# The first front projects head group 0 first, hands its norms to the next segment, and copies queries and keys in token halves on two queues

### What does this kernel compute?

```python
x = x + linear_attention(group_norm(x), w_qkv, gammas, betas)   # 8 batches of 32x32 tokens, 256 channels
t = to_tokens(x)                                                # (8, 1024, 256)
z = layer_norm(t)
q, k, v = split(z @ w_qkv.T)                                    # 8 heads of 32
t = t + softmax(q @ k.T / sqrt(32)) @ v @ w_agg.T + b_agg
t = t + expert_ffn(layer_norm(t))                               # sinkhorn gates, top 128 tokens of each expert
```

### Which lines change?

```diff
+def first_order():
+    steps = [x for x in order(False, True, False) if x[0] not in ("zT", "proj", "v", "square", "norms")]
+    ...
+    early = [*tail[:4], ("zT", 0, 0), ("zT", 1, 0), tail[4], ("proj", 0, 0), tail[5], ("proj", 1, 0), tail[6], tail[7],
+             ("zT", 0, 1), ("zT", 1, 1), ("copy_queries", 0), ("proj", 0, 1), ("proj", 1, 1), ("copy_queries", 1),
+             ("v", 0), ("v", 1), ("v", 2), ("v", 3),
+             ("proj", 2, 0), ("proj", 3, 0), ("proj", 2, 1), ("proj", 3, 1)]
+    squares = [x for j, h in ((2, 0), (3, 0), (2, 1), (3, 1), (0, 0), (1, 0), (0, 1), (1, 1))
+               for x in (("square", j, h), ("norms", j, h))]
+    return head + early, squares
...
+def copy_half(eng, env, tensor, half, copied):
+    hi, lo = env["hi"], env["lo"]
+    stack, j, parts = {"query": (env["query_stack"], 0, (hi, hi, lo)), "key": (env["key_stack"], 1, (hi, lo, hi))}[tensor]
+    tokens = slice(N // 2 * half, N // 2 * (half + 1))
+    for r in range(HG):
+        for quarter, part in enumerate(parts):
+            eng.dma_start(stack[DH * quarter:DH * (quarter + 1), r, tokens].bitcast(F32),
+                          part[DH * r:DH * (r + 1), j, tokens]).then_inc(copied, 16)
...
+HALF_DMAS = 3 * HG * 16
...
+    _, squares = first_order()
+    segments[0].deferred = squares
+    segments[1].chains = [(0.5, 16, squares, segments[0])]
...
                     for h in range(2):
                         for j in range(2):
                             await_read(sp, seg, "proj", j, h)
-                    copy_group(sp, env, 0)
+                        if seg.deferred:
+                            copy_half(sp, env, "key", h, s[f"first_keys_in{h}"])
+                    if not seg.deferred:
+                        copy_group(sp, env, 0)
...
-                if u % UNITS == 0:
-                    await_count(pe, "group_copied0", STACK_DMAS * (a + segments[0].has("front")) if all_fronts else 0)
+                if u == 0 and first_front:
+                    pe.wait_ge(s["first_keys_in0"], HALF_DMAS)
+                    pe.wait_ge(first_queries_in[0], HALF_DMAS)
+                elif u == T // 2 and first_front:
+                    pe.wait_ge(s["first_keys_in1"], HALF_DMAS)
+                elif u == NQB // 2 * T and first_front:
+                    pe.wait_ge(first_queries_in[1], HALF_DMAS)
+                elif u % UNITS == 0:
+                    await_copied(pe, a + segments[0].has("front") if all_fronts else 0)
...
+                elif kind == "copy_queries":
+                    h, = at
+                    pool.wait_ge(s["hi_ready"], projected(seg, 0, h))
+                    await_read(pool, seg, "proj", 0, h)
+                    copy_half(pool, env, "query", h, first_queries_in[h])
```

More of the change, by code:

```diff
@@ L114, in order @@
     return [x for x in steps if wanted[part.get(x[0], "front")]]
+def first_order():
+    steps = [x for x in order(False, True, False) if x[0] not in ("zT", "proj", "v", "square", "norms")]
+    rows = [steps.index(("front_rows", t)) for t in range(T)]
+    head, tail = steps[:rows[0]], [("front_rows", t) for t in range(T)]
+    assert steps[rows[0]:] == tail
+    early = [*tail[:4], ("zT", 0, 0), ("zT", 1, 0), tail[4], ("proj", 0, 0), tail[5], ("proj", 1, 0), tail[6], tail[7],
[5 more added lines that the diff above has]
+    return head + early, squares
 @dataclass(eq=False)
@@ L164 @@
         "head_stats": 0.28, "head_scale": 0.8, "sumv": 0.9, "dots": 3.5, "qT": 0.5, "lin": 1.1, "front_stats": 0.5,
-        "front_rows": 0.1, "zT": 0.9, "proj": 1.8, "v": 1.8, "square": 0, "norms": 0.5, "bound_rows": 0.5,
+        "front_rows": 0.1, "zT": 0.9, "proj": 1.8, "v": 1.8, "square": 0, "copy_queries": 0, "norms": 0.5, "bound_rows": 0.5,
         "bound": 0.3}
 BANKLESS = {"store_stats", "store_rows", "front_stats", "front_rows", "x_stats", "xn", "x_sum", "resid", "head_stats",
-            "head_scale", "square", "bound_rows", "col_scale", "row_sums", "row_scale", "top", "pick", "put"}
+            "head_scale", "square", "copy_queries", "bound_rows", "col_scale", "row_sums", "row_scale", "top", "pick", "put"}
 def bank_uses(slots):
@@ L410, in build_attention @@
     shared_ps = [ctx.enter_context(nc.psum_tensor(f"shared{i}", [P, BANK], F32)) for i in range(2)]
-    names = ("x_loaded group_copied0 group_copied1 v_copied1 max_row_in0 max_row_in1 tokens_out z_out0 z_out1 "
+    names = ("x_loaded first_keys_in0 first_keys_in1 group_copied0 group_copied1 v_copied1 max_row_in0 max_row_in1 tokens_out z_out0 z_out1 "
              "gates_in expert_w_in scaled topped chosen "
@@ L421, in build_attention @@
     assert nums == list(range(nums[0], nums[-1] + 1))
+    first_queries_in = [ctx.enter_context(nc.semaphore(f"first_queries_in{h}")) for h in range(2)]
     picked_in, scattered = ([[ctx.enter_context(nc.semaphore(f"{n}{again}_{i}")) for i in range(PICKED)]
@@ L566 @@
     earlier_front: object = None
+    projections: list = field(default_factory=list)
+    squares: list = field(default_factory=list)
+    deferred: list = field(default_factory=list)
     def has(self, part):
@@ L611, in merged @@
     placed = [(k + i / len(slot), 0, (seg, x)) for k, slot in enumerate(slots) for i, x in enumerate(slot)]
-    for n, (first, stop, steps) in enumerate(seg.chains):
-        placed += [(first + (stop - first) * i / len(steps), n + 1, (seg, x)) for i, x in enumerate(steps)]
+    for n, (first, stop, steps, *of) in enumerate(seg.chains):
+        placed += [(first + (stop - first) * i / len(steps), n + 1, (of[0] if of else seg, x))
+                   for i, x in enumerate(steps)]
     out = [[] for _ in slots]
@@ L630, in lay_out @@
         steps = order(seg.has("attend"), seg.has("front"), seg.has("store"))
+        if seg.deferred:
+            steps = sum(first_order(), [])
         if shifted_by_max:
@@ L634, in lay_out @@
             steps = [("bound_rows",), *steps, ("bound",)]
+        seg.projections, seg.squares = ([x[1:] for x in steps if x[0] == kind] for kind in ("proj", "square"))
+        steps = [x for x in steps if x not in seg.deferred]
         dealt = (PAIRS if seg.has("front") else PAIRS // 2) if seg.has("attend") else 1
@@ L672, in build_segments @@
         "chosen_f expert_w flip first_token_f tokens out_rows").split())
-    squared_order = [x[1:] for x in order(True, True, True) if x[0] == "square"]
     x_preloaded = int(first_x_loaded)
@@ L678, in build_segments @@
     added = T - 1 - DIRECT
+    first_front = next((seg for seg in segments if seg.deferred), None)
+    first_queries_in = env["first_queries_in"]
     last_front = next((seg for seg in reversed(segments) if seg.has("front")), None)
@@ L681, in build_segments, with await_copied, projected @@
     home = {x: seg for slot in plan for seg, x in slot.steps if routing}
+    def await_copied(eng, fronts):
+        if first_front and fronts:
+            for h in range(2):
+                eng.wait_ge(s[f"first_keys_in{h}"], HALF_DMAS)
+                eng.wait_ge(first_queries_in[h], HALF_DMAS)
+            fronts -= 1
+        await_count(eng, "group_copied0", STACK_DMAS * fronts)
+    def projected(seg, j, h):
+        return 8 * seg.fronts + seg.projections.index((j, h)) + 1
     def bank(seg, step):
@@ L734, in await_hi_free @@
     def await_hi_free(eng):
-        await_count(eng, "group_copied0", STACK_DMAS * all_fronts)
+        await_copied(eng, all_fronts)
     def scale_heads(eng, seg, quarter):
@@ L800, in _ @@
                             await_read(sp, seg, "proj", j, h)
-                    copy_group(sp, env, 0)
+                        if seg.deferred:
+                            copy_half(sp, env, "key", h, s[f"first_keys_in{h}"])
+                    if not seg.deferred:
+                        copy_group(sp, env, 0)
             await_count(sp, "x_loaded", 16 * (all_fronts - x_preloaded))
-            await_count(sp, "group_copied0", STACK_DMAS * all_fronts)
+            await_copied(sp, all_fronts)
             await_count(sp, "group_copied1", STACK_DMAS * all_attends)
@@ L947, in step @@
                 elif kind == "norms":
-                    n = squared_order.index(tuple(at))
-                    pe.wait_ge(s["norm_squared"], len(squared_order) * seg.fronts + n + 1)
+                    pe.wait_ge(s["norm_squared"], 8 * seg.fronts + seg.squares.index(tuple(at)) + 1)
                     last = product(ps[:, :], [(head_ones[:, :], norm_sq[:, :])])
@@ L1053, in step @@
                     if at[0] == 0:
-                        await_count(act, "group_copied0", STACK_DMAS * seg.fronts)
+                        await_copied(act, seg.fronts)
                         await_count(act, "group_copied1", STACK_DMAS * seg.groups)
@@ L1079, in step @@
                     j, h = at
-                    n = squared_order.index(tuple(at))
-                    act.wait_ge(s["hi_ready"], len(squared_order) * seg.fronts + 4 * h + j + 1)
+                    n = seg.squares.index(tuple(at))
```

(9 more changed lines are left out.)

### What did one profiled run look like?

The page is one execution under the profiler, slowest core; times in us unless marked ns, Lnnn a source line. Parts: engine busy times, 40 slices in busy tenths (PEclk is TensorE's granted clock), DMA queues, the critical chain, the costliest instruction groups (busy, mean ns, idle before and its releaser), DMA issues.

```text
span 1659.0 us, 27948 instructions
## 1 busy us (share of the span) xinstructions
PE 1390.6 (84%) x10311; PEld 923.7 (56%) x10311; DVE 1061.8 (64%) x2037; ACT 872.8 (53%) x1251; POOL 587.9 (35%) x1142
## 2 busy tenths in 40 slices
PE   5678899898989898989898999899988978976553
PEld 3445556556656656665656565656554655555432
DVE  3326776767675767585848585767678798645721
ACT  2336666666666566656665766566655555521100
POOL 1401520553034404341444134412442032455664
PEclk8889999999989999999999999999999988878777
DMA  2033004400440035003500260027000550243442
GB/s 70 26 91 75 1 26 106 125 13 26 92 138 13 27 77 153 13 27 72 158 14 6 68 182 14 1 58 197 14 2 1 117 166 11 83 148 112 128 144 71
DMA packets 66014, 119.07 MB, mean 72 GB/s; under 512 B 10321, under 2 KB 46162, under 8 KB 65874
## 3 DMA queue, kind: packets, MB, share of 16 engines
q1 hardware_dynamic: 56640, 92.04, 20.7%
q0 software_dynamic: 8192, 25.17, 4.9%
q10 hardware_dynamic: 1042, 0.01, 0.0%
HBM read 29.11 MB, written 33.55 MB: 38 GB/s over the span
## 4 chain that ended last, share of the span: by engine, by line
PE 51%; DVE 20%; issue 9%; POOL 8%; ACT 7%; SPq 2%; another core or an unknown queue 2%; DMA 0%; ACTq 0%; POOLq 0%; DVEq 0%
PE shared L873 29%; PE acc L851 8%; PE scores L829 8%; DVE prob_sum L1489 7%; PE shared L868 3%; DVE acc_sb L1474 3%; ACT probs L1123 2%; PE acc L861 2%; PE acc L848 1%; POOL out_dram L1228 1%; DVE bn L1249 1%; DVE best_i L1406 1%; POOL lo L743 1%; DVE work L1408 1%
## 5 line engine op out<-in xcount | busy, mean ns | idle before, releaser
L1123 ACT ACTIVATE probs<-scores 128x1024 f32<-128x1024 f32 x512 | 515.2, 1023 | 271.1 <-DVE prob_sum L1489 136.1
L1489 DVE TENSOR_TENSOR prob_sum<-prob_sum,probs 128x512 f32<-128x512 f32 x640 | 423.9, 722 | 0.0
L829 PE MATMUL scores<-query_stack,key_stack 96*128 96x256 f32 x2048 | 344.8, 308 | 44.7 <-ACT probs L1123 41.0
L829 PEld LDWEIGHTS scores<-query_stack,key_stack 96*128 96x128 f32 x2048 | 279.1, 196 | 123.2 <-ACT probs L1123 77.3
L851 PE MATMUL acc<-probs,v_all 128*32 128x256 f32 x4096 | 302.1, 402 | 0.4 <-issue 0.4
L1156 POOL TENSOR_TENSOR attn_T<-acc_sb 128x256 f32<-128x256 f32 x64 | 54.9, 858 | 546.8 <-DVE acc_sb L1474 537.0
L873 PE MATMUL shared<-w_sb,chan 128*128 128x512 f32 (+1 forms) x512 | 186.3, 500 | 5.0 <-DVE chan L1310 5.0
L851 PEld LDWEIGHTS acc<-probs,v_all 128*32 128x32 f32 x4096 | 117.2, 113 | 116.2 <-issue 43.8
L873 PE MATMUL shared<-chan,w1T 128*128 128x512 f32 x256 | 127.3, 622 | 8.8 <-DVE lo L1359 6.4
L1489 DVE TENSOR_TENSOR prob_sum<-probs 128x512 f32<-128x512 f32 x128 | 92.4, 762 | 56.6 <-PE acc L861 49.6
L873 PEld LDWEIGHTS shared<-w_sb,chan 128*128 128x128 f32 x512 | 91.1, 191 | 62.3 <-issue 56.0
(11 more groups left out here) (168 smaller groups left out, 2016.5 us busy)
## 6 DMA issues: line engine op xcount, KB each, us to landing
query_stack<-hi SPq DMA_DIRECT2D x128, 128.0 KB, 2.5
key_stack<-hi SPq DMA_DIRECT2D x128, 128.0 KB, 2.5
x_sb<-in_x_dram SPq DMA_DIRECT2D x8, 1024.0 KB, 5.6
key_stack<-lo SPq DMA_DIRECT2D x64, 128.0 KB, 2.5
query_stack<-lo SPq DMA_DIRECT2D x64, 128.0 KB, 2.4
out_dram<-resid SPq DMA_DIRECT2D x16, 512.0 KB
tokens_scratch<-resid SPq DMA_DIRECT2D x16, 512.0 KB
tokens_scratch<-rows SPq DMA_DIRECT2D x16, 512.0 KB, 3.3
```

The costliest lines, as they stand in the source:

```text
L829: last = pe.matmul(score_ps[u % 2][:, QB * r:QB * (r + 1)], key_stack[stack, HG * g + r, P * kt:P * (kt + 1)], query_stack[stack, HG * g + ...
L1123: act.activation(probs[:, u % PROBS, :], score_ps[u % 2][:, :], ACT.Exp, scale=DH ** -0.5) \
L1489: dve.tensor_tensor(total[:, part], probs[:, (u - 1) % PROBS, part] if kt == 1 else total[:, part], probs[:, u % PROBS, part], ALU.add).th ...
```

### How long did it take before?

| | before |
|---|---|
| median of three runs | 1663.41 us (1662.82 to 1664.5) |
| profiled execution, its own time | 1661.75 us |
| its span in the trace | 1659.0 us |
| PE busy | 1390.6 us (84%) |
| DVE busy | 1061.8 us (64%) |
| ACT busy | 872.8 us (53%) |
| POOL busy | 587.9 us (35%) |
| chain that ended last | PE 51%, DVE 20%, issue 9%, POOL 8%, ACT 7% |

### What was predicted before the run?

The prediction took the copy queue to bound segment 0 before and TensorE after: first scores 8.4 us earlier, less 4.2 us for norms in segment 1, net 4.2 us, giving 1659.2 us, with a range of 1655.8 to 1662.6.

### Did it help?

Change in run time: -0.49%.

| | before | after |
|---|---|---|
| median (20 runs each) | 1663.37 us (1656.24 to 1668.23) | 1655.62 us (1650.97 to 1660.66) |
| profiled execution, its own time | 1661.75 us | 1655.6 us |
| its span | 1659.0 us | 1653.2 us |
| PE busy | 1390.6 us | 1389.7 us |
| POOL busy | 587.9 us | 603.5 us |

The ratio is 0.9951, with a 95% interval of 0.9942 to 0.9961: 8.1 us faster (6.5 to 9.6, both as shares of 1663.37). The forecast was 1659.2 us with a range of 1655.8 to 1662.6, so the time lies 0.2 us under the range and the gain is nearly twice the 4.2 us forecast.

What follows compares the result with a forecast made beforehand.

Steps and rivals of the forecast that it cites:

- The copies were the bound, and afterwards TensorE would be: End of segment 0: bound by SyncE's 24 serial copies before, by TensorE after; first scores some 8.4 us earlier.
- Ten groups of matmuls, projections and values, at about 2.0 us each plus one us of waits, from 93 to 114 us: Segment 0 on TensorE: six projections and four values, with bank waits, run from near 93 to near 114 us.
- The 1.98 us: Segment 0 on TensorE: the price per projection or value group, given in the forecast as about 2.0 us.
- The us of waits: Segment 0 on TensorE: about one us of bank waits added to the ten projections and values.
- Moving eight norms costs about 4.2 us in segment 1: Segment 1: 4.0 us of matmuls, partly hidden by idle time, plus square and bank waits; about 4.2 us given back.
- Nothing else changes in segment 1: Segment 1: left unsaid; the forecast counted only the moved norms there, about 4.2 us given back.
- GpSimd's queue might be slow, over 2 us for an issue: Query copies: end near 118 us, first scores only 4.5 us earlier, time about 1663.3 us; no separate chance given.
- The rival in which idle time hides all the norms: Segment 1: idle time hides all eight norms, time near 1655.5 us; no separate chance given.

### Why was the prediction right in direction and too small in size?

The main cause of the outcome: the first scores start 11.54 us earlier, at 110.84 us where they started at 122.38, and segment 1 gives back only 3.0 of it. They start earlier because eight norms, with the bank waits that they bring, left the front, and because the copies no longer hold the scores back once it is short: with split copies and the norms left where they were the first scores came at 118.70 us, with the norms moved as well, and the old order, at 111.30. The kernel is 8.1 us faster (6.5 to 9.6).

- **The copies were the bound, and afterwards TensorE would be.** Right. Before, TensorE stood idle for 2.96 us until the last of 24 copies issued one after another had landed. After, the first scores follow the last projection without a wait. With the new order and moved norms but the old copies the first scores came at 116.64 us, behind a wait of 4.96 us for a copy, and the kernel was only 1.0 us faster (3.7 faster to 1.7 slower).
- **Ten groups of matmuls, projections and values, at about 2.0 us each plus one us of waits, from 93 to 114 us.** This is the step that failed. They ran from 93.89 to 110.84 us, 16.95 us where the sum had 21 (ten times 2.0 and one of waits), so the term was 4.1 us too large; it began 0.9 us later than forecast. The 1.98 us was the busy time of one group of projection matmuls standing alone. Two in a row took 3.67 us and four 7.06, so each further group adds only 1.7, and 0.3 of the 1.98 are counted once for the whole row. The us of waits did not come either. The gain at the first scores was forecast as 8.4 us and was 11.54.
- **Moving eight norms costs about 4.2 us in segment 1.** Right in size, and in part by luck: eight matmuls at 0.5 us are 4.0, and what idle time would hide and what waits for a square or a bank would add was guessed, not priced. With the norms of batch 0 left out, the stretch from the first scores to the fourth block's reciprocal was 87.25 us instead of 91.68, so they cost 4.4. In the whole time this does not show: that kernel was 9.2 us faster than the kernel before (5.5 to 12.8).
- **Nothing else changes in segment 1.** Unsaid, and wrong. Behind the lull before the first scores TensorE's granted clock had stood at 0.50 for about 6 us, and eight score matmuls took 2.08 us; they took 1.1 where the clock stood at 1.00. In the changed kernel the clock stays at 1.00 up to 170 us. Without the norms, and with no such dip up to 170 us either, the stretch to the fourth block's reciprocal was 1.4 us shorter than before the change, 87.25 against 88.64. That hides part of the norms' price: of the 4.4 us, 3.0 are seen. That the clock is the whole of the 1.4 is not shown. Nor is it a gain to rely on: with the copies alone split the stretch to the first reciprocal fell from 24.03 to 22.30 us, but the clock dipped later instead, and at the fourth reciprocal it was 88.49 against 88.64.
- **GpSimd's queue might be slow, over 2 us for an issue.** It did not happen: a half copy took it 0.50 us and SyncE 0.59, and the median from issue to landing was 2.5 us. The Trainium skill (DMA: Bandwidth & Descriptors, Issuing engines are not separate DMA queues) says that issuing on several engines saves only the time of the issue. The trace agrees: 24 half copies of queries and 24 of keys went out side by side, and what the second queue saves is the serial issue of 0.63 us each. Whether it is needed is not shown, as no run has the halves on SyncE's queue alone. By my estimate it is not: 24 half copies for half 0 from 91.76 us at 0.63 us each, and 2.6 to land, end near 109, ahead of the first scores at 110.84.

Net forecast 8.4 - 4.2 = 4.2 us; by positions 11.5 - 3.0 = 8.5 us against one profile of the kernel before and 6.8 against a second one. The rival in which idle time hides all the norms was put at 1655.5 us (its own sum, 1663.4 - 8.4, gives 1655.0). The measured 1655.62 lies beside it by chance: the norms were not hidden, and the first scores came 3.1 us earlier than that rival had them.

Two of the three parts make the gain. Split copies with the norms and the order left as they were gave 4.7 us (2.0 to 7.3), moved norms and the new order with whole copies 1.0 us (3.7 faster to 1.7 slower), and all three 8.1: the moved norms pay only with the split copies. The third part, the new order, is not needed: with split copies, moved norms and the old order the first scores came at 111.30 us although that front began 1.6 us later, and the kernel was 13.4 us faster (9.7 to 17.0) than the kernel before on its chip. Whether the old order is even better stays open, as the two were not timed side by side. The new order with the norms kept in the front gained nothing that could be measured (0.7 us, 3.0 faster to 1.7 slower): each norm took one of the two `shared` banks between two projections, a projection and its norm took 3.47 us, and the first scores came at 121.69. From the third projection to the first scores it was 27.41 us, against 16.95 in the changed kernel. So in a chain of projections a norm costs not its 0.50 us of matmul but about 1.3 us (10.46 / 8), and beside attention about 0.55 (4.4 / 8).

### What carries over to other kernels?

Price a run of matmuls that will stand back to back by start-to-start distances, not by the busy time of a group that stands alone. When a stretch of TensorE that ends in a wait is made seamless, look at the clock as well: read the granted clock behind the wait before the change, and after it over the whole block, since the dip can turn up at a later wait. A small step that is read only much later is dearest where two banks alternate between long steps, so look for its cost in the bank waits of its neighbours, and move it to a stretch whose neighbours are short.

### What did the runs show of the hardware?

- A plain copy of 64 KB took 0.50 us to issue on GpSimd's queue and 0.59 on SyncE's, with a median of 2.5 us from issue to landing over both. A whole copy of 128 KB also took SyncE 0.59, so halving the copies doubled the issues at the same price each.
- Before, TensorE did nothing from 119.42 to 122.38 us, and the granted clock stood at 0.50 from 122 to 128. In the second profile of that kernel a wait of 2.80 us was followed by 0.57 from 123 to 127. Waits of about this length did not always do it: 2.84 us up to 143.88 before the change and 3.52 us up to 132.49 in the changed kernel left the clock at 1.00, and with split copies alone the clock was at 0.50 behind 2.85 us up to 138.47.
- With the norms kept between the projections the clock fell to about 0.50 from 124 to 130 us, though no wait ahead of it was over 1.26 us. What decides it stays open.
- One kernel's positions move by 1 to 4 us from profile to profile: in the two profiles of the unchanged kernel the last block's reciprocal stood at 1460.31 and 1464.83 us, and the tail behind it took 198.7 and 206.5 us. Differences of 2 or 3 us in the whole time are not to be read from one profile each; in segment 1, where few steps have run, the two agreed to 0.6 us (88.64 and 88.08 us from the first scores to the fourth reciprocal).
